# Attention decoder on one core: tables loaded ahead of the second part, value products of two tiles made together, per-batch layer-norm work moved from VectorE to other engines

### What does this kernel compute?

```python
# cross attention: x + xattn(layernorm(x), ctx)
q = heads(query @ Wq.T + bq); k = heads(key @ Wk.T + bk); v = heads(value @ Wv.T + bv)
scores = einsum('bhqd,bhkd->bhqk', q, k) / SCALE
top_scores, top_idx = top_k(scores, 32)
w = softmax(top_scores)
out = einsum('bhqk,bhqkd->bhqd', w, v at top_idx)      # then @ Wo.T + bo
# third part: x + real(ifft(fft(layernorm(x)) @ w_freq)) + bias
```

### Which lines change?

It is several edits in one. The fold tables, signs, DFT table and key and value weights get buffers of their own and are loaded by the sync queue during the last batch of the first program. The first batch makes all its key slices ahead of its value slices, and VectorE instead of GpSimd makes the low parts of its context and queries. The value products of the two tiles of a step are made in one go at the end of the step, ordered over four column strips of TensorE, with two PT buffers, and their output is copied one step later. The score buffers are six instead of seven, in pairs that rotate over steps of all batches. Of the per-batch work, the two normalisations go from VectorE to ScalarE (with a scale and a centre made by GpSimd), and the addition of the cross-attention output goes to a copy on ScalarE and an addition on GpSimd. The empty instructions (`settle`) after waits go.

```diff
+class Early:
...
+    def load(self, sp):
+
+        A = self.A
+        sp.dma_start(self.signs[:, :, :, :], A["fold_signs"]).then_inc(self.signs_in, 16)
+        for c in range(CC):
+            rows = slice(128 * c, 128 * c + 128)
+            for n in FOLDS:
+                sp.dma_start(self.fold[n][:, c, :], A["W" + n][rows, :]).then_inc(self.fold_in[c], 16)
+            sp.dma_start(self.dft[:, c, :], A["dft"][rows, :]).then_inc(self.fold_in[c], 16)
+        for u in range(2 * CC):
+            w, c = ("WkT", "WvT")[u // CC], u % CC
+            sp.dma_start(self.staged[u][:, :], A[w][128 * c:128 * c + 128, :]).then_inc(self.w_in, 16)
...
+                    if cur and not nxt:
+                        sp.wait_ge(qk_mm, QB * B)
+                        early.load(sp)
...
-    RING, SLOTS = 4, 7
+    RING, SLOTS = 4, 6
...
+    FIRST_SLICES = sorted(SLICES, key=lambda x: x[1])
 
     PLAN = [([12], [13]), ([], [0, 1]), ([2], [3]), ([4, 5], [6]), ([], [7, 8, 9]), ([10], []), ([], [11])]
-    assert [n for a, b in PLAN[1:] + PLAN[:1] for n in a + b] == list(range(NSL))
+    FIRST_PLAN = [([8, 9, 10], [11, 12, 13]), ([], [0, 1]), ([2], [3]), ([4], []), ([], []), ([], []), ([5, 6, 7], [])]
+    for plan in (PLAN, FIRST_PLAN):
+        assert [n for a, b in plan[1:] + plan[:1] for n in a + b] == list(range(NSL))
...
-        PT = sb("PT", [128, KC, 128])
+        PT = [sb(f"PT{n}", [128, KC, 128]) for n in range(2)]
...
+        SETUP = [(ident[:, :], A["ident"]), (tail_keys[:, :], A["tail_keys"]),
+                 (bq[:, :], A["xbq"]), (bk[:, :], A["xbk"]), (bv[:, :], A["xbv"]),
+                 (WqT[:, :, :], A["WqT"].rearrange("(c p) o -> p c o", p=128)),
                  (WoT[:, :, :], A["WoT"].rearrange("(c p) o -> p c o", p=128)),
-                 (ident[:, :], A["ident"]), (tail_keys[:, :], A["tail_keys"]),
...
-        def slot(t):
-
-            return SLOTS - 1 if t.rest else 2 * (t.i // 2 % 3) + t.i % 2
+        def slot(b, t):
+
+            return 2 * ((len(STEPS) * b.const + t.i // 2) % 3) + t.i % 2
...
+            if s > 2:
+                older = [(b, par, t) for t in STEPS[s - 3]] if tiles else []
+            else:
+                older = [(pb, 1 - par, t) for t in STEPS[4 + s]] if prev else []
+            return cur, last, old, coming, older
+
+        def parts_done(b, t):
+
+            return b.count(PARTS, min(2 * (t.i - t.i % 2) + 4, PARTS))
...
+
+        def plan_of(b):
+
+            return PLAN if b.const else FIRST_PLAN
+
+        def slice_of(b, n):
+
+            return (SLICES if b.const else FIRST_SLICES)[n]
+
+        def context_of(b, half):
+
+            return (cH, cL) if b.const or half == 0 else (cH0, cL0)
 
...
+            def scales(done):
+                order.after(order.mark(pool.tensor_tensor(rstd[:, :], mv[:, 1:2], minus_half[:, :], ALU.pow)))
+                pool.tensor_scalar(center[:, :], mv[:, 0:1], rstd[:, :], -1.0, ALU.mult, ALU.mult).then_inc(done, 1)
...
+                    for x in older:
+                        place_output(*x)
                     for x in last:
                         weights(*x)
...
                     if s == 0 and nxt:
                         pool.wait_ge(var1_ready, bn.count(1, 1))
-                        pool.tensor_tensor(rstd[:, :], mv[:, 1:2], minus_half[:, :], ALU.pow).then_inc(rstd1_ready, 1)
+                        scales(rstd1_ready)
+                    if s == 3 and prev:
+                        pool.wait_ge(y_kept, b.count(1, 0))
+                        pool.wait_ge(xb_ready, b.count(1, 0))
+                        pool.tensor_tensor(x2[:, :], x2[:, :], xin[:, :], ALU.add).then_inc(x2_ready, 1)
+                    if s == 5 and tiles and nxt:
+                        query_low(bn)
+                    for x in first + second:
+                        if slice_of(x[0], x[2])[1] == "K":
+                            key_low(*x)
                     if s == 3 and prev:
                         pool.wait_ge(var2_ready, b.count(1, 0))
-                        pool.tensor_tensor(rstd[:, :], mv[:, 1:2], minus_half[:, :], ALU.pow).then_inc(rstd2_ready, 1)
+                        scales(rstd2_ready)
+                    if s in (0, 3) and tiles and nxt:
+                        for piece in range(2):
...
-                            key_low(*x)
-                    for x in old:
-                        place_output(*x)
...
-                half, kind, k = SLICES[n]
+                half, kind, k = slice_of(bn, n)
                 k0, kn = HALVES[half]
-                if n % 7 == 0:
+                if n % 7 == 0 or not bn.const and n == 4:
                     pe.wait_ge(ctx_lo, bn.count(4, 2 * half + 2))
                 need(pe, kv_out, bn.count(NSL, n - 1))
+                cH, cL = context_of(bn, half)
...
                 for k in range(KC):
                     last = pe.transpose(pT[:, 128 * k:128 * k + t.rows],
-                                        S[slot(t)][0:t.rows, KEY0[k]:KEY0[k] + 128], ident[0:t.rows, 0:t.rows])
...
+            def strip_order(sizes):
+
+                at, order = {}, []
+                for n, (strip, columns) in enumerate(sizes):
+                    for k in range(KC):
+                        order.append((at.get(strip, 0), n, k))
+                        at[strip] = at.get(strip, 0) + columns
+                return [(n, k) for _, n, k in sorted(order)]
+
+            def values(one, two):
+
+                blocks = []
+                for tb, tp, t in (one, two):
+                    if t.i == 0:
+                        pe.wait_ge(kv_out, tb.count(NSL, NSL))
+                    blocks += [(tb, tp, t, x) for x in t.blocks()]
+                tb, tp, t = one
+                need(pe, o_kept, tb.count(GROUPS, sum(x.t == 2 for x in TILES[:t.i])))
+                tb, tp, t = two
+                pe.wait_ge(pt_ready, tb.count(NT, t.i + 1))
+                pe.wait_ge(rz_ready, tb.count(NT, t.i + 1))
+                for tb, tp, t, (_, cols, to, g, q) in blocks:
+                    r, at = slot(tb, t), T * (g % 2)
                     pe.matmul(pO[to:to + DH, DEN + at + q.start:DEN + at + q.stop],
                               rZ[:, r:r + 1].broadcast_to((128, DH)), ident[:, cols], start=True, stop=True)
-                for k in range(KC):
-                    for _, cols, to, g, q in t.blocks():
-                        last = pe.matmul(pO[to:to + DH, NUM + at + q.start:NUM + at + q.stop],
-                                         V[tp][:, k, 128 * g + to:128 * g + to + DH], PT[:, k, cols],
-                                         start=k == 0, stop=k == KC - 1)
-                        if k == KC - 1:
-                            last.then_inc(o_mm, 1)
+                for n, k in strip_order([(x[2], x[4].stop - x[4].start) for _, _, _, x in blocks]):
+                    tb, tp, t, (_, cols, to, g, q) = blocks[n]
+                    at = T * (g % 2)
+                    last = pe.matmul(pO[to:to + DH, NUM + at + q.start:NUM + at + q.stop],
+                                     V[tp][:, k, 128 * g + to:128 * g + to + DH], PT[t.i % 2][:, k, cols],
+                                     start=k == 0, stop=k == KC - 1)
+                    if k == KC - 1:
...
                         ins.then_inc(f_mm, 1)
                     for x in slices(s, 0, b, par, tiles, nxt):
                         project(*x)
-                    if old:
-                        values(*old[0])
+                    if len(old) == 1:
+                        rest_values(*old[0])
...
-                    if s == 2 and not tiles and nxt:
-                        pe.wait_ge(q_ready, CC)
+                    if s == 2 and tiles and not prev:
+                        pe.wait_ge(q_ready, bn.count(CC, CC))
...
                     if len(old) > 1:
-                        values(*old[1])
+                        values(*old)
...
         def _(act):
+            act.wait_ge(early.w_in, 16 * len(WSPLIT))
+            for u, (wh, _, c) in enumerate(WSPLIT):
+                act.activation(wh[:, c, :], early.staged[u][:, :], ACT.Copy).then_inc(w_hi, 1)
...
+                    cur, last, old, coming, older = tiles_at(s, b, par, tiles, prev, nxt)
                     if old:
                         keep_weights_T(*old[0])
+                    for x in older:
+                        if not x[2].rest:
+                            keep_output(*x)
                     for x in last:
                         exps_left(*x)
...
+                    if s == 4 and prev:
+                        act.wait_ge(rstd2_ready, b.count(1, 0))
+                        act.activation(xin[:, :], x2[:, :], ACT.Identity, bias=center[:, 0:1],
+                                       scale=rstd[:, 0:1]).then_inc(xn2_ready, 1)
...
+                    if s == 0 and nxt:
+                        act.wait_ge(rstd1_ready, bn.count(1, 1))
+                        act.activation(xin[:, :], xin[:, :], ACT.Identity, bias=center[:, 0:1],
```

(97 more changed lines are left out.)

161 lines of the change are left out of this document (73 added, 88 removed).

### What did one profiled run look like?

How to read it: one execution, slowest core, us unless ns; L and a number is a source line. 1 busy time by engine, 2 the same in 40 slices (tenths; PEclk the granted TensorE clock), 3 DMA queues, 4 the chain that set the end, 5 groups by cost and what they waited for, 6 DMA issues and landing times. The chain is left out here.

```text
span 2321.6 us, 50944 instructions
## 1 busy us (share of the span) xinstructions
PE 2076.8 (89%) x19760; PEld 1627.4 (70%) x19760; DVE 1950.9 (84%) x3662; ACT 1266.3 (55%) x2464; POOL 1277.2 (55%) x1473
## 2 busy tenths in 40 slices
PE   2899999999957889999999999999999999999966
PEld 1566666666644778787787787887878778788754
DVE  4757676676722499999999999999999999999995
ACT  4333333333312476766666666766666766666652
POOL 2555646465641465656556656556556655665642
PEclk9999999999968899999999999999999999999977
DMA  5000000000036100000001000010000000100000
GB/s 190 12 16 20 16 23 13 23 13 26 9 82 191 30 19 13 30 26 21 18 21 38 19 20 25 13 37 18 20 26 23 28 18 21 37 18 21 8 1 11
DMA packets 41501, 70.42 MB, mean 30 GB/s; under 512 B 4639, under 2 KB 21167, under 8 KB 41261
## 3 DMA queue, kind: packets, MB, share of 16 engines
q1 hardware_dynamic: 35868, 56.31, 7.8%
q0 software_dynamic: 3632, 7.58, 1.4%
q10 hardware_dynamic: 1760, 3.28, 0.5%
HBM read 60.54 MB, written 9.86 MB: 30 GB/s over the span
## 5 line engine op out<-in xcount | busy, mean ns | idle before, releaser
L1384 DVE MATCH_REPLACE8 ca_W<-ca_top,ca_W 128x722 f32<-128x722 f32 (+1 forms) x624 | 553.1, 892 | 0.0
L1372 DVE MAX8 ca_top<-ca_W 128x8 f32<-128x722 f32 (+1 forms) x624 | 536.8, 897 | 2.2
L950 POOL TENSOR_TENSOR ca_S<-ca_S,ca_W 128x722 f32<-128x722 f32 (+1 forms) x208 | 358.6, 1743 | 270.5 <-ACT ca_W L1229 270.5
L1229 ACT ACTIVATE ca_W<-ca_W,ca_shift 128x722 f32<-128x722 f32 (+1 forms) x208 | 185.6, 892 | 83.8 <-DVE ca_W L1384 83.7
L927 POOL TENSOR_TENSOR ca_KL<-ca_K,ca_KH 128x384 fp32r<-128x384 f32 (+1 forms) x128 | 122.7, 959 | 191.5 <-ACT ca_KH L1221 189.7
L1251 ACT ACTIVATE ca_PT<-ca_pT 128x768 f32<-128x768 f32 (+1 forms) x208 | 163.4, 786 | 105.4 <-PE ca_pT L1091 105.1
L88 PE MATMUL ca_pS<-ca_KH,ca_QH 128*128 128x362 f32 (+1 forms) x384 | 149.7, 390 | 79.1 <-ACT ca_S L1246 77.4
L1124 PE MATMUL ca_pO<-ca_PT,ca_V 128*32 128x56 f32 (+5 forms) x4608 | 216.9, 225 | 0.0
L1239 ACT ACTIVATE ca_S<-ca_S,ca_shift 128x722 f32<-128x722 f32 (+1 forms) x208 | 175.8, 891 | 60.8 <-POOL ca_shift L942 60.5
L1362 DVE MAX8 ca_top<-ca_S 128x8 f32<-128x722 f32 (+1 forms) x208 | 178.9, 897 | 28.2 <-ACT ca_S L1246 27.7
L88 PE MATMUL ca_pF<-ca_cH,ca_WkH 128*128 128x338 f32 (+1 forms) x512 | 191.8, 375 | 10.2 <-POOL ca_cL L935 9.5
(11 more groups left out here) (212 smaller groups left out, 5178.0 us busy)
## 6 DMA issues: line engine op xcount, KB each, us to landing
ca_raw<-in_ctxT SPq DMA_DIRECT2D x32, 384.0 KB, 4.2
ca_raw<-in_ctxT SPq DMA_DIRECT2D x32, 338.0 KB, 3.0
sa_xin<-in_x SPq DMA_DIRECT2D x16, 200.0 KB
sa_xres<-in_x SPq DMA_DIRECT2D x16, 200.0 KB
x_scratch<-sa_x SPq DMA_DIRECT2D x16, 200.0 KB
x_scratch<-y_scratch POOLq DMA_DIRECT2D x16, 200.0 KB, 15.1
ca_xin<-x_scratch SPq DMA_DIRECT2D x16, 200.0 KB
ca_x<-x_scratch SPq DMA_DIRECT2D x16, 200.0 KB
```

The costliest lines, as they stand in the source:

```text
L950: pool.tensor_tensor(S[k][rows, :], S[k][rows, :], W[r][rows, :], ALU.subtract).then_inc(p_ready, 1)
L1229: act.activation(W[r][rows, :], W[r][rows, :], ACT.Exp, bias=shift[rows, r:r + 1], scale=SCALE).then_inc(f_ready, 1)
L1372: n_of[t.i] = order.mark(dve.max(top[r][rows, 8 * k:8 * k + 8], W[r][rows, :]))
L1384: ins = dve.match_replace(W[r][rows, :], eight, W[r][rows, :], REMOVED)
```

### How fast was the old version?

| what | value |
|---|---|
| median of 3 runs | 2322.45 us (2321.08 to 2322.66) |
| profiled execution: its own time, and its span | 2323.47 us, 2321.6 us |
| busy over the span: PE, DVE, ACT, POOL | 2076.8, 1950.9, 1266.3, 1277.2 us |
| busy of DVE in 100 us from 1500 | 99.37 us |
| VectorE waited for the loads of the fold tables | 28.1 us in 4 waits |
| TensorE waited for the low part of the context, 700 to 880 us | 9.5 us in 2 waits |
| value products (L1124), PE busy over the span | 216.9 us in 4,608 matmuls |

### What happened to the run time?

Run time went down by 2.7%.

The changed kernel takes 2257.65 us (median of 4 runs, 2255.66 to 2262.3) against 2321.76 us before, measured beside it (4 runs, 2319.46 to 2322.66). The ratio is 0.9728, with a 95% interval from 0.9711 to 0.9746: 64 us less. The span of the profiled execution goes from 2321.6 to 2255.8 us.

The account below looks back on a forecast made before the run. The prediction took VectorE to bound the kernel from the first tile on. It summed 2322 - 37 (instructions) - 3 (empty instructions) - 40 (way to first tile) + 2 (tail) = 2244 us, and said 2248 for new waits, range 2232 to 2275.

Parts of the forecast that it names:

- VectorE bounds the batches, and TensorE's relief gives nothing by itself: From the first tile on: VectorE busy 1425.5 of 1435 us is the bound; shared value products shorten TensorE, gaining nothing themselves.
- Three instructions of 1.15, 0.68 and 0.61 us by fifteen batches are 37 us, and the empty instructions 2 to 3 us more: VectorE's batches: losing 2.44 us per batch gives 37 us; dropped empty instructions give at most 2 or 3 us more.
- 4 for new waits: VectorE in the batches: some of its gain turns into waits for scores, so 2248 us instead of the summed 2244.
- The early loads give 25 us: Ahead of the first tile: the fold waited 28 us in all for tables, of which 25 us are gained.
- Three value slices and the bias product out of the way give 11 us: Ahead of the first tile: this work leaves the way to it, estimated at 11 us.
- the 744 foretold: Start of the first tile: near 744 us instead of 784 us.
- The low part of the context made on VectorE saves some 6 us: Ahead of the first tile: TensorE waits twice for the context's low part; VectorE's version should save some 6 us.
- the forecast's 40 us for the way to the tiles: Ahead of the first tile: early loads, context's low part and moved slices with bias product together give about 40 us.
- The tail gets 2 us longer, by the copy and addition in place of one addition: End of the kernel: a copy and an addition replace one addition, about 2 us longer.
- The rival, a new wait of 1 us in each of 105 steps: VectorE's steps: tighter engine coupling costs 105 us against the gain of 78, about 2350 us; slower by over 0.2%: chance 0.03.

### Why was the prediction right in direction and range, and where its sum was off?

The forecast was 2248 us with a range of 2232 to 2275; it took 2257.65.

**Main cause.** The gain has two parts of similar size. The way from the first program's end to the second tile of the first batch went from 110.07 to 70.02 us, about half of it because the fold tables and weights were loaded ahead of time: with the loads alone put back the kernel took 2278.48 us, 21 us more. And the stretch from there to the end of the last tile went from 1504.14 to 1473.67 us, because VectorE, which is busy for 99.3% of it, lost two normalisations and an addition per batch. With that move alone made in the kernel before, it took 2294.73 us instead of 2321.1. With that work alone put back into the changed kernel, it took 2276.85 us, 19 us more, and that stretch was 23.6 us longer.

**"VectorE bounds the batches, and TensorE's relief gives nothing by itself."** Right but for 4 us. With each tile's value products made apart again, TensorE had 77 us more of value matmuls and the kernel took 2261.94 us, 4 us more. Two effects on VectorE are behind these 4 us: it waited 7.0 us instead of 0.6 for the moved addition on GpSimd, and it was busy for 3.5 us less, since its small product of 32x64 values no longer met GpSimd. So the shared products do what the forecast said of them: they make up for TensorE's smaller slack.

**"Three instructions of 1.15, 0.68 and 0.61 us by fifteen batches are 37 us, and the empty instructions 2 to 3 us more."** This is the term that was mis-sized: the stretch of the tiles became 30.5 us shorter instead of about 40, of which the forecast gave up 4 for new waits. The 37 us were the right price of the instructions in the kernel before, where they took 36.6 us and where moving them alone cut VectorE's busy time by 35.4 us. What was missing is what their leaving brings back. With the move alone, VectorE waited 7.0 us for the addition that was now GpSimd's, and 29.6 us were left. In the whole change its busy time fell by 32.2 us: its small product took 0.50 instead of 0.38 us on average, as it met GpSimd's addition of the bias in 11 batches instead of 4 (1.8 us), the loads of the eight maxima took 78 instead of 75 ns (1.9 us), and a bias addition of 0.7 us now lay between the tiles. Its idle time grew by 1.7 us: three new waits for scores in the first batch add 3.5, and its short gaps are smaller than before. The empty instructions gave nothing that shows: with all of them back the kernel took 2260.19 us, within the scatter, and its tile stretch was 0.2 us shorter, though VectorE's short gaps ahead of its later maxima grew by 1.1 us.

The same work also has another price in another kernel. Put back into the changed kernel it cost 23.6 us of the stretch and not 36.6: the first normalisation took 0.77 us there instead of 1.15, and the small product went back to 0.22 us (4.2 us less). The mean of 1.15 us was one over five normalisations of 0.53 to 0.54 us and ten of 1.05 to 1.89 us. All ten began while a GpSimd subtraction was under way, and four of the five short ones just before it began. That the subtraction lengthened them is likely, but no kernel had it moved alone.

**"The early loads give 25 us."** They gave 21. The forecast had said that the x rows, which are summed in DRAM, may take back some of it, and they are what holds the tiles now: with the loads early, the chain of work that ends at the first tile goes over these rows (22.96 us of DMA and 3.15 us of loading), and VectorE waits 2.05 us for the first of them. With the loads put back, the chain goes over all of them, and the last is not a table but a value weight, for which ScalarE waits 54.9 us. So the 28 us that VectorE waited for tables were a near figure for the gain, but not its measure; how the gain is shared between tables and weights was not tried.

**"Three value slices and the bias product out of the way give 11 us."** The slices alone gave 7.2 us up to the second tile, for the old order put back cost that much; the bias product was not tried by itself. But the old order also gave back 3.45 us in the first batch, where the crowded slices had made VectorE wait for scores three times. The forecast counted only what left the way to the first tile and not what the same work did after it. Also, the first tile by itself is a poor mark: in the changed kernel it starts at 742.72 us, close to the 744 foretold, and then the second one waits 5.72 us, because three key slices stand between the two scores.

**"The low part of the context made on VectorE saves some 6 us."** Not isolated. TensorE's two waits for it, 9.5 us before, are gone, and after loads (21.2 us) and order (7.2 us) some 11.7 us of the 40.05 are left for it, for the key and value weights split earlier, and for the bias product that moved. How they share these was not tried; nor were the six score buffers, which show no new wait of VectorE in the later batches. So the forecast's 40 us for the way to the tiles came out as 40.05, but with terms of 21.2, 7.2 and 11.7 us in place of 25, 11 and 6: that close a hit is luck.

**"The tail gets 2 us longer, by the copy and addition in place of one addition."** It was 1.7 us longer, and the moved work accounts for it. In the changed kernel 2.06 us pass from the end of the output projection to the statistics, over the copy and the addition, instead of 0.82, and 1.88 us from the statistics to the transposes, over the centre and ScalarE's normalisation, instead of 1.32: 1.8 us more. TensorE's matmuls on the way took about as long as before (16.1 against 16.5 us), at a granted clock of 0.62 against 0.66. That the clock did not disturb the forecast is luck: with VectorE's work put back the tail took only 27.5 us, 1.9 us less through that work and 3.3 us less in these matmuls, at a granted clock of 0.81.

**The rival, a new wait of 1 us in each of 105 steps.** It did not happen. After the first batch VectorE is busy for 99.4% as before.

### What carries over to other kernels?

Where one engine is busy for 99% of a stretch, what it does per round is the price list, and other engines' savings, even 77 us of them, are worth what they remove of its waits. Moving an instruction off that engine gains its time less what the move brings back: the wait for the engine that now does the work (7.0 of 36.6 us here), and collisions of other instructions whose neighbours in time have changed. Before a row's mean is used as a price, look at its shortest and longest: a mean of 1.15 us over 0.53 to 1.89 us holds for this kernel and its order only. When work is taken off the way to the first result, follow it to where it goes, look for the chain that comes next (here the x rows), and measure the start by the point from which the bounding engine runs without a wait, not by its first instruction.

### What did the runs show of the hardware that was not expected?

With the shared value products TensorE had less work and a lower clock. In the windows view from 870 to 2200 us (stretch, busy time of TensorE, its weight loads, VectorE, ScalarE and GpSimd, granted clock, DMA share, GB/s) the changed kernel comes first and the one with each tile's value products made apart second:

```profile
870.00:2200.00 1330.00, 1201.69 (x11195) 1024.59 (x11195) 1322.65 (x2370) 934.21 (x1757) 818.83 (x959) 0.94 0.08 22
870.00:2200.00 1330.00, 1248.59 (x11181) 1049.37 (x11179) 1316.30 (x2364) 936.67 (x1757) 818.41 (x961) 0.98 0.08 22
```

All profiles with the products apart are at 0.97 to 0.99, all with the shared ones at 0.94 or 0.95. Part of the time that the strips save is so taken back at the lower of the two clock levels, as a group of score matmuls shows, in the same order:

```profile
L89 PE MATMUL ca_pS<-ca_KL,ca_QH 128*128 128x362 f32 x348 | 124.2, 357 | 0.0
L89 PE MATMUL ca_pS<-ca_KL,ca_QH 128*128 128x362 f32 x348 | 117.1, 336 | 0.0
```

As VectorE bounds the kernel, this costs nothing here. Whether it is the smaller share of busy time or the order over the strips that lowers the clock was not tried.

VectorE's maxima hardly feel GpSimd: they take 897 ns before and 899 ns now, although GpSimd is busy for 818.8 instead of 786.5 us of the 1330. The product with two SBUF inputs and the plain scaling of 100x512 values took up to three or four times their shortest time (the small product from 0.222 to 0.898 us in the changed kernel, the normalisation from 0.532 to 1.892 us in the kernel before).

A scaling in the fold took 14 times its usual time while GpSimd issued the sums of the x rows in DRAM and zeroed buffers:

```profile
685.18 0.36 DVE L1404 TENSOR_SCALAR early_fold_pp<-early_fold_pp,early_signs 128x257 f32<-128x257 f32 x1
691.18 5.00 DVE L1404 TENSOR_SCALAR early_fold_pp<-early_fold_pp,early_signs 128x257 f32<-128x257 f32 x1
691.41 6.77 POOL L948 MEMSET ca_QH<- 128x1600 f32 x1
```

All five kernels with the tables early show it, at 4.86 to 5.00 us. Where the tables came late, the scaling that ran at the time of these instructions took 1.97 us in the kernel before and 2.75 us with the loads put back. The cause is argued from the overlap alone.
